# Attention scores on the two row halves of TensorE, with filler behind the strips

## The chip, the cores and the metric

The kernel runs on one core of a Trainium2 chip. The metric is the device time of one execution in microseconds, and lower is better. Engines are TensorE (PE in the profile, PEld for its weight loads), VectorE (DVE), ScalarE (ACT), GpSimd (POOL) and SyncE (SP), whose queue issues the transfers.

## The reference

A gated cross-attention layer and a gated feed-forward layer, both with a residual. `x` and the context are (8, 256, 512), with 32 query heads of 16 and 8 key/value groups, so 4 query heads share a group.

```python
qh = (q @ Wq.T).reshape(N, S_, HEADS, HEAD_DIM).transpose(0, 2, 1, 3)
kh = (k @ Wk.T).reshape(N, S_, GROUPS, HEAD_DIM).transpose(0, 2, 1, 3)
vh = (v @ Wv.T).reshape(N, S_, GROUPS, HEAD_DIM).transpose(0, 2, 1, 3)
kh = jnp.repeat(kh, GROUP_HEADS, axis=1)
vh = jnp.repeat(vh, GROUP_HEADS, axis=1)
score = jnp.einsum('bhqd,bhkd->bhqk', qh, kh) / math.sqrt(HEAD_DIM)
attn = jax.nn.softmax(score, axis=-1)
out = jnp.einsum('bhqk,bhkd->bhqd', attn, vh)
...
x = x + jnp.tanh(g_xattn[0]) * _L0_xattn_ref(_layernorm(x, axis=-1), ctx_2048, ctx_2048, ...)
x = x + jnp.tanh(g_ffn[0]) * _L0_ffn_ref(_layernorm(x, axis=-1), ...)
```

The feed-forward layer is a shared gated block of 2048 and a routed one of 256, the latter scaled by the softmax weights of the top two of 8 router logits.

## The kernel before, in words

All is in float32; a product in the fast format is made of three, with each operand split into a high and a low part (`three`: low x high, high x low, high x high). Every engine has its own program, written out by hand, and semaphores couple them. So the order of the code on each engine is the order of the work.

The 2048 rows are 4 blocks of 512 tokens (two batches each). A block is 8 steps (`s`), each for one batch (`bb`) and one chunk of 8 heads (`c`), which are two groups of four heads. A step is 8 units (`u`). The first block and the last are written out, and the two in the middle are a loop over `t`. In step `n`:

- `sm_unit` (L1296) makes the scores of step `n + 2` with queries on the output's partitions: two matmuls of 256 columns in a bank. VectorE's `maximum` (L887) takes the maximum of each row. Two banks alternate, and a unit waits for the maximum of two units before.
- `mt_job` transposes the maxima, ScalarE negates them (`m_copy`), and `put_max` on SP's queue puts them as one more row under the queries.
- `st_unit` (L1306) makes the scores of step `n` again, transposed, with that row: one matmul of 512 columns. ScalarE takes the exponential (L740). `STB` are its two banks.
- `pv_unit` (L1316) multiplies values and exponentials, four heads side by side in 32 output columns each, in plain float32 (two records per matmul). VectorE transposes, divides and transposes back (`o_turn`, `inverse`, `divide`), and the result is split (`a_high`, `a_low`).

The score products have 65 and 66 rows of contraction: the query's high part, again its high part and its low part (16 rows each) against key high, low and high, zeros, and the row of maxima. To bring 8 heads of 16 values each to 16 partitions, queries and keys go through a scratch in DRAM: `write_q_high`, `write_q_low`, `write_k`, then `read_q` (L283, three transfers) and `read_k` (L295, three), all on SP's queue in code order.

Between the units TensorE runs *filler*: the output projection of the batch before (`f_part`), the next block's transposed input (`x_job`), its query projection (`q_part`) and its keys and values (`kv_part`), with `PJ`, banks 6 and 7, as their target. In some steps every unit or every second one has a filler part of three matmuls, in others half of the units have none. In the last block GpSimd, VectorE and ScalarE also prepare the input and the first weights of the feed-forward part, which follows in 36 rounds.

Of the kernel before, what the change touches and what calls it, by code (L numbers as in the profile page):

```python
# [9 lines left out]
P = 128  # L10
# [11 lines left out]
CONSTS = 2  # L22
SM = P // 2 + 1
MROW = SM
ST = MROW + 1
VW = 32
# [16 lines left out]
def build(nc, x, ctxT, wq, wk, wv, wfc, bfc, g_x, g_f, w_gu, w_dn, w_r, out):  # L43
    f32, f32r = mybir.dt.float32, mybir.dt.float32r
    ALU, ACT, AX = mybir.AluOpType, mybir.ActivationFunctionType, mybir.AxisListType
    q_scr = nc.dram_tensor("q_scr", (2, BLOCKS, CHUNKS, P, BLOCK), f32, kind="Internal").ap()
    k_scr = nc.dram_tensor("k_scr", (2, BLOCKS, P, BLOCK), f32, kind="Internal").ap()

    with ExitStack() as ctx:
# [21 lines left out]
        raw0 = sb("raw0", [P, 8, SLOT])  # L71

# [14 lines left out]
        q_st = sb("q_st", [P, CHUNKS, HC, S], f32r, att)  # L87
        k_st = sb("k_st", [P, 2, GROUPS, S], f32r, att)
        vT = sb("vT", [P, BLOCK], f32, att)
        wfc_h = sb("wfc_h", [P, DC, D], f32r, att)  # L90
# [4 lines left out]
        aT_h = sb("aT_h", [P, DC, S], f32r, att)  # L95
        aT_l = sb("aT_l", [P, DC, S], f32r, att)
# [6 lines left out]
        aT = sb("aT", [P, S], f32, att)  # L103
# [6 lines left out]
        def a_split(high, last_batch):  # L110

            if last_batch:
                part = qx_h if high else qx_l
                return part[:, :, :].rearrange("p a (b q) -> p (a b) q", q=S)
            return aT_h if high else aT_l


# [6 lines left out]
        w_h0 = sb("w_h0", [P, 7, SLOT], f32r)  # L124
        w_l0 = sb("w_l0", [P, 7, SLOT], f32r)
# [24 lines left out]
        STB, OTB, TPB, PJ = bank[2:4], bank[4], bank[5], bank[6:8]  # L150
# [13 lines left out]
        k_wr = sem("k_wr")  # L164
# [17 lines left out]
        sm_full, max_ok = sem("sm_full"), sem("max_ok")  # L182
        mt_tr, mt_cp = sem("mt_tr"), sem("mt_cp")
        st_full, exp_ok, pv_ok = sem("st_full"), sem("exp_ok"), sem("pv_ok")
# [19 lines left out]
        def sm_banks(n):  # L204

            return 4 if isinstance(n, int) and n < 2 else 2

        def x_bank(tb, j):

            return bank[j] if isinstance(tb, int) and tb == 0 else PJ[j % 2]  # L210

        def split_unit(s):

            return 5 if s in (3, 6, 7) else 4
# [44 lines left out]
        def _(sp):  # L259
            def r(ap):  # L260
                return ap.bitcast(f32)

            def load_cx(tb, c):

                if not (isinstance(tb, int) and tb == 0 and c < 2):
                    sp.wait_ge(cx_split, DC * tb + c - 1)
                sp.dma_start(cx_raw[:, c % 2, :], ctxT[tb, c, :, :]).then_inc(in_cx[c % 2], 16)

            def write_q_high(tb, oc):
                sp.wait_ge(q_hi, CHUNKS * tb + oc + 1)  # L270
# [1420 lines left out]
```

## Time and profile before

| | us |
|---|---|
| median of 3 runs (lowest, highest) | 951.04 (948.07, 953.18) |
| profiled execution, whole | 952.46 |
| its span, first to last instruction | 950.7 |
| busy: TensorE, VectorE, GpSimd, ScalarE | 905.9, 646.8, 487.2, 343.8 |

The share of an engine is over the whole span, and the attention part and the feed-forward part have different loads, so the stretches have to be read apart. Matmuls are pipelined: a record of 0.39 us may follow the one before after 0.23 us, so starts are compared, not durations.

### The profile page before, as it was taken

Reading aid. Unit: us, or ns where it says so; the run is one execution under the profiler, and the core shown is the slowest. Engines: PE = TensorE matmul, PEld = TensorE weight load, DVE = VectorE, ACT = ScalarE, POOL = GpSimd, SP = SyncE. Lnnn points to the kernel's source line nnn. Section 1 sums busy time; section 2 is a strip of 40 time slices with the busy share of each in tenths; the row PEclk is TensorE's granted clock in tenths of the full one; section 3 lists DMA queues with packets and bytes.
Section 4 is the critical chain, followed back from the end, with each engine's and each line's share of the span. In section 5 each row is a group of like instructions: output and inputs, shape, how many; then the busy total and the mean of one; then the engine's idle time right before and its main releaser. Section 6 shows DMA issues by size and latency. Waiting matters only on the chain.

```text
span 950.7 us, 14873 instructions
## 1 busy us (share of the span) xinstructions
PE 905.9 (95%) x4896; PEld 701.5 (74%) x4896; DVE 646.8 (68%) x1083; ACT 343.8 (36%) x637; POOL 487.2 (51%) x485
## 2 busy tenths in 40 slices
PE   4688999998999999999999999999999999999998
PEld 3566666675677666688888888887688888888887
DVE  6577887877877887576665665656865656566566
ACT  5165556555655577322111221225312211222112
POOL 4201301300130269888666876664679666786650
PEclk9778999999999999999999999999999999999999
DMA  7863334334443420311211212111312111111102
GB/s 272 166 167 70 94 101 85 88 77 95 85 104 78 91 38 17 99 38 64 67 44 44 66 44 66 44 46 45 117 61 67 45 44 55 55 56 54 44 1 88
DMA packets 42346, 70.83 MB, mean 75 GB/s; under 512 B 5312, under 2 KB 21184, under 8 KB 42048
## 3 DMA queue, kind: packets, MB, share of 16 engines
q1 hardware_dynamic: 42304, 70.29, 27.6%
q8 instruction: 24, 0.39, 0.2%
q14 instruction: 18, 0.15, 0.1%
HBM read 55.33 MB, written 14.68 MB: 74 GB/s over the span
## 4 chain that ended last, share of the span: by engine, by line
PE 71%; issue 17%; DVE 4%; DMA 3%; POOL 2%; ACT 2%; SPq 0%; POOLq 0%; DVEq 0%; ACTq 0%
PE bank L1241 21%; PE bank L1242 20%; PE bank L1243 20%; PE bank L1316 3%; PE bank L1296 3%; PE bank L1306 3%; PE bank L1246 1%; POOL xa L461 1%; DMA q_scr<-qx_l 1%; DMA q_st<-q_scr 1%; POOL cx_l L430 1%; PE bank L1565 1%; DMA wfc_raw<-wfc 1%; DVE mcol L887 1%; DVE x_l L1206 1%
## 5 line engine op out<-in xcount | busy, mean ns | idle before, releaser
L887 DVE TENSOR_REDUCE mcol<-bank 128x2 f32<-128x512 f32 x256 | 169.9, 678 | 53.1 <-PE bank L1296 52.2
L1241 PE MATMUL bank<-x_l,w_h 128*128 128x512 f32 x504 | 197.3, 391 | 2.7 <-DVE u L1077 2.5
L740 ACT ACTIVATE probs<-bank 128x512 f32<-128x512 f32 x256 | 150.4, 594 | 126.6 <-PE bank L1306 125.5
L1243 PE MATMUL bank<-x_h,w_h 128*128 128x512 f32 x504 | 196.2, 389 | 0.0
L1242 PE MATMUL bank<-x_h,w_l 128*128 128x512 f32 x504 | 196.1, 389 | 0.0
L595 ACT ACTIVATE hT_h<-bank 128x512 fp32r<-128x512 f32 x72 | 43.2, 600 | 360.4 <-DVE bank L1179 351.4
L551 POOL TENSOR_TENSOR w_l<-raw,w_h 128x512 fp32r<-128x512 f32 (+1 forms) x144 | 162.3, 1159 | 2.9
L1089 DVE SCALAR_TENSOR_TENSOR xa<-bank,tgf,xa 128x512 f32<-128x512 f32 x128 | 96.1, 751 | 77.7 <-PE bank L1243 77.6
L1296 PE MATMUL bank<-k_st,q_st 65*128 65x256 f32 x512 | 114.7, 313 | 15.9 <-DMA q_st<-q_scr 10.8
L1296 PEld LDWEIGHTS bank<-k_st,q_st 65*128 65x128 f32 x512 | 93.5, 202 | 47.7 <-DVE mcol L887 16.6
L430 POOL TENSOR_TENSOR cx_l<-cx_raw,cx_h 128x512 fp32r<-128x512 f32 x12 | 15.6, 1299 | 198.9 <-ACT cx_h L595 198.9
L1241 PEld LDWEIGHTS bank<-x_l,w_h 128*128 128x128 f32 x504 | 94.6, 188 | 25.9 <-DVE u L1077 3.7
L1241 PE MATMUL bank<-dn_l,hT_h 128*128 128x512 f32 x288 | 112.1, 389 | 1.7 <-issue 1.7
L1242 PE MATMUL bank<-dn_h,hT_l 128*128 128x512 f32 x288 | 112.0, 389 | 0.0
L1243 PE MATMUL bank<-dn_h,hT_h 128*128 128x512 f32 x288 | 112.0, 389 | 0.0
L1243 PEld LDWEIGHTS bank<-x_h,w_h 128*128 128x128 f32 x504 | 94.6, 188 | 19.9
L1242 PEld LDWEIGHTS bank<-x_h,w_l 128*128 128x128 f32 x504 | 94.6, 188 | 19.2
L1306 PE MATMUL bank<-q_st,k_st 66*128 66x512 f32 x256 | 102.5, 404 | 1.8 <-ACT probs L740 1.8
L1077 DVE TENSOR_TENSOR u<-bank,r 128x512 f32<-128x512 f32 x72 | 49.8, 691 | 68.5 <-PE bank L1243 68.5
L560 POOL CAST dn_h<-dnraw 128x512 fp32r<-128x512 f32 x36 | 22.1, 613 | 111.8 <-PE bank L1243 92.4
L548 POOL CAST w_h<-raw 128x1792 fp32r<-128x1792 f32 x36 | 63.7, 1769 | 29.5 <-DVE x_l L1206 18.0
L1316 PE MATMUL bank<-probs,vals 128*32 128x256 f32 x1024 | 70.7, 395 | 0.0
(148 smaller groups left out, 1371.8 us busy)
## 6 DMA issues: line engine op xcount, KB each, us to landing
raw<-w_gu SPq DMA_DIRECT2D x36, 512.0 KB, 3.3
q_st<-q_scr SPq DMA_DIRECT2D x96, 128.0 KB, 3.8
dnraw<-w_dn SPq DMA_DIRECT2D x36, 256.0 KB, 2.7
xa<-x SPq DMA_DIRECT2D x4, 1024.0 KB, 7.9
cx_raw<-ctxT SPq DMA_DIRECT2D x16, 256.0 KB, 3.6
q_scr<-qx_h SPq DMA_DIRECT2D x16, 256.0 KB, 2.1
q_scr<-qx_l SPq DMA_DIRECT2D x16, 256.0 KB, 2.3
out<-xa SPq DMA_DIRECT2D x16, 256.0 KB, 2.0
```

The source lines that it names most:

```text
L548: g.tensor_copy(w_h[f][:, :, :], raw[f][:, 0:7, :]).then_inc(gu_hi, 1)
L551: last = g.tensor_tensor(w_l[f][:, part, :], raw[f][:, part, :], w_h[f][:, part, :].bitcast(f32), ALU.subtract)
L740: nc.scalar.activation(probs[:, p, 2 * (u % 2):2 * (u % 2) + 2, :], STB[u % 2][:, :].rearrange("p (r q) -> p r q", r=2), ACT.Exp, scale=fl ...
L887: v.tensor_reduce(mcol[:, par, at:at + 2], bank[u % sm_banks(n)][:, :].rearrange("p (r k) -> p r k", r=2), AX.X, ALU.max).then_inc(max_ok, 1)
L1077: return v.tensor_tensor(out, psum[:, :], part[:, :], ALU.add)
L1089: v.scalar_tensor_tensor(tile, source[:, :], scale, tile, ALU.mult, ALU.add).then_inc(acc_ok, 1)
L1241: mm(out, a_h, b_l, start=start, stop=False, skip_group_check=onto)
L1242: mm(out, a_l, b_h, start=False, stop=False, skip_group_check=onto)
L1243: return mm(out, a_h, b_h, start=False, stop=stop, skip_group_check=onto)
L1296: last = mm(bank[u % banks][:, j * S:(j + 1) * S], q_st[0:SM, c, h, qt * P:(qt + 1) * P], k_st[0:SM, bb, 2 * c + g2, :], start=True, stop= ...
L1306: mm(STB[u % 2][:, :], k_st[0:ST, bb, 2 * c + g2, kt * P:(kt + 1) * P], q_st[0:ST, c, h:h + 2, :], start=True, stop=True).then_inc(st_full, 1)
L1316: last = mm(OTB[32 * r:32 * r + VW, g2 * S:(g2 + 1) * S], vals[:, bb, kt, 2 * c + g2, :], probs[:, p, r, :], start=kt == 0, stop=kt == 1)
```

## The change

Each group of four heads now has a row half of its own: of the two groups of a chunk, one stands on partitions 0 to 63 and the other on 64 to 127, in 48 rows (49 with the maxima) instead of 65 and 66. `q_st` and `k_st` become half as long. The units are taken in pairs (`sm_pair`, `st_pair`), the same product for both groups, one on each row half, into two banks. The maxima have three banks (0, 1 and 5) in the middle of the kernel. Bank 5 is free because the transposed maxima share bank 4 with the values' products. The order of the units is by keys first and then by group.

In the scratch a query's high and low row lie side by side (`(BLOCKS, CHUNKS, P, 2, BLOCK)`). A read is four transfers instead of three, two for each row half, still with pieces of 1 KB, and it waits for the values' products (`pv_ok`) instead of the scores. The keys' high part is written twice and the low part to a scratch of its own, and their read is four transfers too.

Filler is put behind the pair of scores, and behind the values where they follow, and is spread over nearly all pairs. The output projection has two sets of split inputs (`aT_h0`, `aT_h1`), and one bank where two took turns. GpSimd no longer clears the query tile, and `w_h0`, `w_l0` lie apart from the attention's memory.

```diff
-CONSTS = 2
-SM = P // 2 + 1
+CONSTS = 1
+SM = 3 * DH
+ROWS = P // 2
...
-        def sm_banks(n):
-
-            return 4 if isinstance(n, int) and n < 2 else 2
+        def sm_bank(n, s, u):
+
+            return bank[u % 4] if isinstance(n, int) and n < 2 else bank[(0, 1, 5)[(UNITS * s + u) % 3]]
...
+            def scored(n):
+
+                sp.wait_ge(pv_ok, 4 * n)
...
+            def read_q(tb, bb, c, n, fresh):
+
+
+                if not fresh:
+                    scored(n)
+                sp.wait_ge(q_wr[c], 32 * (tb + 1))
+                for e in range(2):
+                    at, rows, tok = e * ROWS, slice(e * ROWS, (e + 1) * ROWS), slice(bb * S, (bb + 1) * S)
+                    sp.dma_start(r(q_st[at:at + 2 * DH, c, :, :]),
+                                 q_scr[tb, c, rows, :, tok].rearrange("(h d) a q -> (d a) h q", d=DH)).then_inc(q_rd[c], 16)
+                    sp.dma_start(r(q_st[at + 2 * DH:at + 3 * DH, c, :, :]),
+                                 q_scr[tb, c, rows, 0, tok].rearrange("(h d) q -> d h q", d=DH)).then_inc(q_rd[c], 16)
...
-            g.memset(q_st[0:SM, :, :, :].bitcast(f32), 0.0).then_inc(consts, 1)
...
-                mm(STB[u % 2][:, :], k_st[0:ST, bb, 2 * c + g2, kt * P:(kt + 1) * P], q_st[0:ST, c, h:h + 2, :],
-                   start=True, stop=True).then_inc(st_full, 1)
+            def sm_pair(n, s, v, bb, c):
+
+
+
+                qt, half = v // 2, v % 2
+                if isinstance(n, int) and n < 2:
+                    if UNITS * n + 2 * v >= 4:
+                        pe.wait_ge(max_ok, UNITS * n + 2 * v - 2)
+                else:
+                    pe.wait_ge(max_ok, UNITS * n + 2 * v - (0 if s == 0 and v == 0 else 1))
                 for j in range(2):
-                    h = g2 * RH + half * 2 + j
-                    last = mm(bank[u % banks][:, j * S:(j + 1) * S], q_st[0:SM, c, h, qt * P:(qt + 1) * P],
-                              k_st[0:SM, bb, 2 * c + g2, :], start=True, stop=True)
-                last.then_inc(sm_full, 1)
+                    for e in range(2):
+                        rows = slice(e * ROWS, e * ROWS + SM)
+                        last = mm(sm_bank(n, s, 2 * v + e)[:, j * S:(j + 1) * S],
+                                  q_st[rows, c, 2 * half + j, qt * P:(qt + 1) * P], k_st[rows, bb, c, :],
+                                  start=True, stop=True)
+                        if j == 1:
+                            last.then_inc(sm_full[e], 1)
+
+            def st_pair(n, v, bb, c):
+
+                kt, half = v // 2, v % 2
+                if isinstance(n, int) and n == 0 and v == 0:
+                    pe.wait_ge(max_ok, 2 * UNITS)
+                else:
+                    pe.wait_ge(exp_ok, UNITS * n + 2 * v)
+                for e in range(2):
+                    rows = slice(e * ROWS, e * ROWS + ST)
+                    mm(STB[e][:, :], k_st[rows, bb, c, kt * P:(kt + 1) * P], q_st[rows, c, 2 * half:2 * half + 2, :],
+                       start=True, stop=True).then_inc(st_full[e], 1)
...
+                        if s == 4 and v == 0:
+                            pe.wait_ge(v_cp, nx + 1)
+                            q_part(nx, 0, 0)
+                        if s == 4 and v == 1:
+                            q_part(nx, 0, 1)
+                            q_part(nx, 0, 2)
```

On TensorE, in the loop, the fifth step before (`s == 4`), units 2 and 3 and the start of unit 4, stood without filler between its scores:

```order
L1296 MATMUL bank0<-k_st,q_st 128x256 [waits max_ok]
L1296 MATMUL bank0<-k_st,q_st 128x256
L1306 MATMUL bank2<-q_st,k_st 128x512 [waits exp_ok]
L1321 REGISTER_ALU [waits mt_cp]
L1246 MATMUL bank5<-ident,mcol 16x128 [waits max_ok]
L1293 REGISTER_ALU
L1296 MATMUL bank1<-k_st,q_st 128x256 [waits max_ok]
L1296 MATMUL bank1<-k_st,q_st 128x256
L1306 MATMUL bank3<-q_st,k_st 128x512 [waits exp_ok]
```

The second pair of the same step now (`v == 1`), with its scores in pairs of banks and two parts of the query projection behind them, begins so:

```order
L1296 MATMUL bank5<-k_st,q_st 128x256 [waits max_ok]
L1296 MATMUL bank0<-k_st,q_st 128x256
L1296 MATMUL bank5<-k_st,q_st 128x256
L1296 MATMUL bank0<-k_st,q_st 128x256
L1308 REGISTER_ALU
L1311 MATMUL bank2<-q_st,k_st 128x512 [waits exp_ok]
L1311 MATMUL bank3<-q_st,k_st 128x512
L1327 REGISTER_ALU [waits mt_cp]
L1241 MATMUL bank4<-ident,mcol 16x128 [waits ob_ok,max_ok]
L1236 MATMUL bank7<-xnT_l,wq_h 128x512
L1237 MATMUL bank7<-xnT_h,wq_l 128x512
L1238 MATMUL bank7<-xnT_h,wq_h 128x512
```

The two units' scores have become one run, the maxima are transposed to bank 4, and filler has moved up from the later units.

On SP's queue, in the first block, the read of the next block's first query chunk stood so before, in the sixth step (`s == 5`), with the row of maxima and the write of the second chunk behind it; the first chunk was written two steps earlier:

```order
L283 DMA q_st<-q_scr 16x8x256 [waits q_wr0,st_full]
L283 DMA q_st<-q_scr 16x8x256 x2
L300 DMA q_st<-mT 1x8x128 [waits mt_cp]
L300 DMA q_st<-mT 1x8x128
L271 DMA q_scr<-qx_h 128x512 [waits q_hi]
L275 DMA q_scr<-qx_l 128x512 [waits q_lo]
```

Now the write of that chunk is right ahead of its read:

```order
L280 DMA q_scr<-qx_h 128x512 [waits q_hi]
L280 DMA q_scr<-qx_l 128x512 [waits q_lo]
L297 DMA q_st<-q_scr 32x4x256 [waits q_wr0,pv_ok]
L299 DMA q_st<-q_scr 16x4x256
L297 DMA q_st<-q_scr 32x4x256
L299 DMA q_st<-q_scr 16x4x256
L319 DMA q_st<-mT 1x8x128 [waits mt_cp]
L319 DMA q_st<-mT 1x8x128
```

The write moved to the end of the fifth step, the read has a fourth transfer, and both stand ahead of the maxima.

## Rows read from the trace of the kernel before

**Rows 1.** The page: busy shares of the engines, and the chain by engine.
```profile
PE 905.9 (95%) x4896; PEld 701.5 (74%) x4896; DVE 646.8 (68%) x1083; ACT 343.8 (36%) x637; POOL 487.2 (51%) x485
...
PE 71%; issue 17%; DVE 4%; DMA 3%; POOL 2%; ACT 2%; SPq 0%; POOLq 0%; DVEq 0%; ACTq 0%
```

**Rows 2.** Stretches: start:end, length, busy time of each engine, clock, DMA share, GB/s.
```profile
54.70:141.30 86.60, 80.31 (x558) 56.62 (x557) 68.95 (x126) 50.35 (x100) 11.77 (x10) 0.94 0.44 105
141.30:231.50 90.20, 85.95 (x599) 60.39 (x597) 69.61 (x122) 51.06 (x101) 10.31 (x8) 0.96 0.39 86
231.50:316.70 85.20, 82.67 (x598) 58.59 (x597) 69.17 (x122) 50.98 (x101) 10.32 (x8) 1.00 0.42 90
316.70:389.30 72.60, 69.25 (x539) 45.59 (x537) 56.56 (x106) 49.40 (x97) 53.07 (x56) 1.00 0.26 53
389.30:950.70 561.40, 553.76 (x2490) 452.41 (x2486) 348.01 (x552) 124.94 (x215) 384.35 (x387) 1.00 0.17 55
```

**Rows 3.** Stretches, columns as in rows 2: four steps of the third block.
```profile
263.50:276.00 12.50, 12.18 (x84) 8.79 (x83) 9.77 (x15) 6.90 (x14) 6.02 (x5) 1.00 0.30 74
276.00:285.50 9.50, 9.27 (x71) 6.48 (x70) 7.45 (x14) 5.91 (x12) 1.73 (x2) 1.00 0.68 139
285.50:297.40 11.90, 11.90 (x84) 8.82 (x83) 8.63 (x15) 5.30 (x11) 0.00 (x0) 1.00 0.20 34
297.40:306.70 9.30, 9.22 (x71) 6.42 (x70) 7.74 (x15) 5.62 (x12) 0.00 (x0) 1.00 0.49 128
```

**Rows 4.** Timeline of TensorE: start, us, line, what.
```profile
197.14 0.40 PE L1242 MATMUL bank<-wfc_h,aT_l 128*128 128x512 f32 x1
197.38 0.39 PE L1243 MATMUL bank<-wfc_h,aT_h 128*128 128x512 f32 x1
197.60 0.40 PE L1296 MATMUL bank<-k_st,q_st 65*128 65x256 f32 x2
197.84 0.39 PE L1306 MATMUL bank<-q_st,k_st 66*128 66x512 f32 x1
198.16 1.07 PE L1316 MATMUL bank<-probs,vals 128*32 128x256 f32 x16
199.16 0.50 PE L1241 MATMUL bank<-wfc_l,aT_h 128*128 128x512 f32 x1
```

**Rows 5.** Who waited for whom, 54 to 389 us: total, times, longest.
```profile
PEld bank L1296 <- DVE mcol L887: 16.6, 35, 0.8
...
PEld bank L1316 <- ACT probs L740: 3.5, 13, 0.4
```

**Rows 6.** Groups by line, 231.5 to 316.7: busy us, mean ns, idle before.
```profile
L887 DVE TENSOR_REDUCE mcol<-bank 128x2 f32<-128x512 f32 x65 | 43.6, 679 | 12.5 <-PE bank L1296 12.4
L740 ACT ACTIVATE probs<-bank 128x512 f32<-128x512 f32 x65 | 38.3, 595 | 32.9 <-PE bank L1306 32.7
...
L862 DVE TENSOR_TENSOR xnT_l<-bank,xnT_h 128x512 fp32r<-128x512 f32 x4 | 2.7, 685 | 0.0
...
L905 DVE BATCH_NORM_STATS2 stats<-xa x4 | 2.7, 674 | 0.0
```

**Rows 7.** Timeline of SP's queue, a query read in the second block.
```profile
214.68 1.30 SPq L283 DMA_DIRECT2D q_st<-q_scr  x3
```

**Rows 8.** The page: DMA issues, KB each, us from issue to landing.
```profile
q_st<-q_scr SPq DMA_DIRECT2D x96, 128.0 KB, 3.8
...
q_scr<-qx_l SPq DMA_DIRECT2D x16, 256.0 KB, 2.3
```

**Rows 9.** Timeline of TensorE in the second block.
```profile
219.69 0.50 PE L1296 MATMUL bank<-k_st,q_st 65*128 65x256 f32 x2 [2.20 <-DMA q_st<-q_scr]
...
221.56 1.93 PE L1316 MATMUL bank<-probs,vals 128*32 128x256 f32 x16
```

**Rows 10.** Timeline of GpSimd at the start.
```profile
2.05 6.92 POOL L444 MEMSET q_st<- 65x8192 f32 x1
```

**Rows 11.** Timeline of GpSimd in the last block.
```profile
339.08 0.73 POOL L499 TENSOR_TENSOR xs<-xs 128x256 f32<-128x256 f32 x1 [15.54 <-ACT xs L595]
...
380.30 4.71 POOL L551 TENSOR_TENSOR w_l<-raw,w_h 128x512 fp32r<-128x512 f32 x4
```

More of the change, by code:

```diff
@@ L108, in build @@
         att.close()
[L110 to L115, printed above, removed]
+        a_split = {True: (aT_h0, aT_h1), False: (aT_l0, aT_l1)}
         pflat = probs[:, :, :, :].rearrange("p a r s -> p (a r s)")
@@ L338, in body @@
                     n = STEPS * t + s
-                    if s + 3 < STEPS or not last and s != 6:
+                    if s + 3 < STEPS or not last:
                         e = s + 3
@@ new lines, in body @@
+                        if not first:
+                            if s in (1, 2) and u == 3:
+                                f_sum(t - 1, 1, s - 1)
+                            if s == 1 and u == 7:
+                                f_stats(t - 1, 0, 1)
+                            if s == 2 and u == 6:
+                                f_stats(t - 1, 1, 0)
+                            if s == 3 and u == 4:
+                                f_stats(t - 1, 1, 1)
+                        if last:
+                            if (s, u) in ((5, 3), (6, 1)):
+                                f_sum(t, 0, s - 5)
+                            if (s, u) in ((6, 4), (7, 4)):
+                                f_stats(t, 0, s - 6)
+                            if s == 0 and u == 0:
+                                dve.wait_ge(ln2_stats, HTILES)
+                                for i in range(HTILES):
+                                    aggregate(1, i, ln2_var)
+                            if s == 0 and u == 5:
+                                norm2_rows(0, 0, HTILES)
+                            continue
@@ L1476, in body @@
[L1476 to L1477 removed]
+                                pe.wait_ge(f_add, TILES * t - 2)
+                            x_job(nx, 0)
+                        if s == 0 and v == 3:
+                            pe.wait_ge(x_lo, TILES * nx + 1)
+                            x_job(nx, 1)
+                        if s == 1 and v in (1, 3):
+                            pe.wait_ge(x_lo, TILES * nx + 2 + v // 2)
+                            x_job(nx, 2 + v // 2)
@@ new lines, in body @@
+                        if s == 2 and v == 0:
+                            pe.wait_ge(x_lo, TILES * nx + 4)
+                            vt_job(t, 1)
+                        if s == 2 and v == 1:
+                            pe.wait_ge(vt_cp, 2 * t + 2)
+                            kv_part(nx, 0, 0)
+                        if s == 2 and v == 2:
+                            if not first:
+                                pe.wait_ge(f_add, TILES * t)
+                            kv_part(nx, 1, 0)
```

553 lines of the change are left out of this document (266 added, 287 removed).

## The prediction

> **What bounds the kernel now.** I read the page first. TensorE is busy for 95% of the span and holds most of the chain that ended last [rows 1]. A share over the whole span says nothing about one stage, so the stretches come next [rows 2]. The program has two parts: the attention with its start, to 389.3 us, and the feed-forward part, 561.4 us. The diff leaves the products of the second part alone, so its time is kept. In the attention part the three blocks of eight steps took 86.6, 90.2 and 85.2 us and the last one 72.6 us. Their clocks are 0.94, 0.96, 1.00 and 1.00.
>
> The block from 231.5 us is the clean one, and I read it step by step [rows 3]. TensorE is busy for 82.7 of 85.2 us, VectorE for 69.2, ScalarE for 51.0. So TensorE sets the pace, and VectorE is the next engine, 16 us below it. The step from 285.5 to 297.4 us has no TensorE idle time at all. It serves to calibrate prices.
>
> **Prices from the rows.** Inside a run of 128-row work one 512-column matmul follows another every 0.235 us, two 256-column score matmuls take 0.24 us, and a 66-row score matmul is due its slot of 0.23 us [rows 4]. The values matmuls (128*32) come as 16 records in 1.07 us. The last is about 0.40 long, so a round of four records starts every (1.07 - 0.40) / 3 = 0.22 us, and four rounds are 0.88 us. They begin at 198.16 where the next slot was due at 198.07: 0.09 us. Their last round frees the array at 198.16 + 0.88 = 199.04. The next filler matmul is written at 199.16 but is 0.50 long in place of 0.39, so it works from 199.27: a return to the full array costs 0.23 us, of which 0.11 is its weight load laid bare. From 198.07 to 199.27 one group of values matmuls costs 1.20 us.
>
> A step before is therefore 8 units x (0.24 + 0.23) = 3.76, two groups of values 2.40, one transposition of the maxima 0.10: 6.26 us. A block has 120 filler matmuls (48 for the queries, 24 for keys and values, 48 for the output), which at 0.235 are 28.2 us, and 20 transpositions at about 0.1, 2 us. That gives 8 x 6.26 + 30.2 = 80.3 us. Check: a step with 24 filler matmuls gives 6.26 + 5.64 = 11.9, and the calibration step took 11.9 [rows 3]. The clean block took 85.2, so 4.9 us are waits; over the attention part weight loads of the scores waited 16.6 us for maxima and those of the values 3.5 us for exponentials [rows 5].
>
> **The change part by part.**
> *Scores on row halves.* Each score product has 48 or 49 rows and stands on one half of the rows, and the two of a pair go to two banks. No row of the trace has two row tiles at work. The nearest are the values matmuls, four column tiles side by side, whose 16 records cost four rounds [rows 4]. I take the same for two row halves: four 256-column matmuls 0.24 us and two 512-column ones 0.23 us, a burst of 0.47 us for what took 0.94. Bounds: 0.47 (full overlap) and 0.94 (none). A step has four bursts, which saves 1.88 us.
>
> *The switches this buys.* Every burst now leaves the full array. Entry: 0.09 as for the values, and the 128-column weight load laid bare as on the return, 0.11: 0.20 us. Return to the filler: 0.23. Behind two of the four bursts stand the values, whose own entry (0.09) and return (0.23) were paid before. Entries are 4 x 0.20 and returns of bursts with no values behind them 2 x 0.23: 1.26 us. Bounds of an entry: 0.09 and 0.32 (a whole round trip). So a step without filler becomes 6.26 - 1.88 + 1.26 = 5.64 us. A block becomes 8 x 5.64 + 30.2 = 75.3 us of TensorE, 5.0 less. The gain is small beside what halving the scores suggests, because two thirds of it is paid back in switches. The balance is even when each of the four bursts costs 0.16 us more than I took.
>
> *Filler spread over pairs.* Before, whole runs of units had no filler and others three matmuls each. In the clean block the steps with 24 filler matmuls take 12.5 and 11.9 us, and those with 12 of them 9.5 and 9.3 [rows 3]. After, the counts by step are 9, 12, 15, 12, 18, 18, 18, 18 and nearly every pair has three or six. TensorE then needs 8.7, 9.4, 9.3, 8.5, and four times 9.9 us. VectorE does the same operations, 69.2 us a block, but its extra ones crowd in the second step (two splits of the transposed input, one sum, one statistics). The block has 17 such extra operations of about 0.68 us [rows 6], 11.8 us in all, which leaves (69.2 - 11.8) / 8 = 7.2 us as the base of a step, and four of them make that step 10.0 us. Taking the larger engine in each step adds 0.6 us there and little elsewhere, so the floor of a block is 76 us.
>
> *Waits that come.* With three banks a score pair waits for the maximum of the first unit of the pair before. Between two pairs TensorE has about 2.4 us of its own work, and this maximum takes 679 ns [rows 6], unless VectorE lags. The score pair for the exponentials waits for both exponentials of the pair before, 1.2 us of ScalarE at 595 ns each [rows 6] behind the 0.39 us of the matmul [rows 4], again inside 2.4 us. The small single waits on the one projection bank, where a transposition waits for the split before it, I take at 0.3 to 0.8 us, some three per block. Together with VectorE's lag I leave 4 us of waits per block, against 4.9 before. A block is then 80 us.
>
> *Queues and transfers.* SP now issues four transfers per read where it issued three, at some 0.43 us each [rows 7], with the same 384 KB (a transfer lands 3.8 us after its issue [rows 8]). They also begin later, after the values of the step before and not after its scores. A read issued at 214.68 fed scores at 219.69, 5.0 us [rows 7, 9]. With one issue more and the later start it ends near 7.5 us of a step of 9.8, which covers it. Tight is one place: the first query chunk of the next block is split at the end of the fifth step, written (2.3 us to landing [rows 8], twice 0.4 us to issue) and read in the sixth. I get the last landing within a microsecond of its use at the seventh. Behind that read stands the row of maxima on the same queue, which is due at the same time. I cost it at nothing. If its cover is gone it is 1 to 3 us in each of three blocks. The third write for the keys (256 KB) has more than a step of cover. The clearing of the query tile by GpSimd, 6.92 us from 2.05, ends at 9.0 [rows 10], when the inputs have just landed, and the first scores are 30 us away, so it is worth nothing.
>
> *Block by block.* From 141.3 us: this block has a wait of 2.20 us for a query read, and behind it values matmuls 1.93 long in place of 1.07 [rows 9] in a block whose mean clock is 0.96 [rows 2]; with the fillers beside them some 1.5 us more. The new order writes that chunk earlier in the block. I take 81.5, a gain of 8.7. From 231.5 us: 80, gain 5.2. First block: its start is bound by loads that stay. Gain 4.6. Last block: six of eight steps have both score kinds, 6 x 0.62 = 3.7 less, and GpSimd limits it. It began its work on the feed-forward input at 339.08, 22.4 us into the block, and ended the first weight split at 385.01, 45.9 us later [rows 11], before the first feed-forward product at 389.3. With copies perhaps 1 us earlier that product can't start before 67 us into the block. So 69.6, gain 3.0. The sum is 4.6 + 8.7 + 5.2 + 3.0 = 21.5 us. The profiled execution took 952.46 us (span 950.7), which gives 931. The median of the three runs, 951.04, is 1.4 lower, so I predict **930 us**.
>
> One rule speaks against the full overlap. "TensorE: Matmul & The Clock Gate" of the Trainium skill, section on measured speedup against the span model, has four row tiles at 3.07 times, 77% of four. By that share a burst would be 0.61 us, which takes 4 x 0.14 x 30 steps = 17 us from the gain, an estimate that ends at 947, near rival E; no row here shows two row tiles.
>
> **The rivals.**
> *A, VectorE and ScalarE become the bound.* VectorE is at 69.2 of 76 us, 91%, and a pair waits for it as a pair. For it: maxima already held score weight loads for 16.6 us [rows 5]. Against it: the two engines have 2.4 us of cover per pair. Then only the 3.7 us of the bad stretch are won: 947 to 951. "TensorEngine Tiling (Array Packing)" of the Trainium skill, section PSUM Bottleneck, says that tiling speeds TensorE and not the emptying of its banks, which is this case; the rows show VectorE 16 us below TensorE before.
> *B, slower: the switches cost more than the overlap brings.* If entry and return are each 0.32 us, a step's switches are 4 x 0.32 + 2 x 0.32 = 1.92 plus 2 x 0.09 on the values' returns, 2.1 in place of 1.26. The step is then 0.2 us longer than before. If the entry of the values behind a burst costs another 0.1 twice, it is 0.4 us, 12.6 us over 30 steps, less the 3.7 us of the bad stretch: 960. It decides from 0.16 us per burst. Only one pair of switches is measured, and that on columns.
> *C, the halves run one after the other.* Then 1.26 us of switches come per step and nothing goes, 38 us in 30 steps, less some 8 us for the bad stretch and even filler: 981.
> *D, the waits go too.* The even filler leaves 1 us of waits per block and the last block reaches 67: gains 10, 14, 9 and 5.5, 38 us, 913.
> *E, partial overlap*: the burst ends a third of the way from 0.47 to 0.94, at 0.62 us, which costs 4 x 0.15 x 30 = 18 us of the gain: 948.
>
> **How the numbers follow.** Forecast (922 to 942) 0.55, D 0.12, A 0.12, B 0.11, E 0.06, C 0.04. A measurement of this kernel tells about 0.5% (4.8 us) from no change. The forecast and D are faster, of A and E a third is faster and most of the rest is the same, B and C are slower. That gives faster 0.73, same 0.11, slower 0.16. The range takes in D, the forecast, A and E: 912 to 953, with 0.84 of the chance.
>
> **What would show it.** Right: the middle blocks take 79 to 82 us; four 256-column score matmuls start as two near-simultaneous pairs about 0.12 us apart; a burst costs about 0.47 us and the entry 0.2; VectorE is busy for over 85% of a block; waits for maxima stay under 3 us a block; the feed-forward part stays at 561 us. Wrong: starts of the two halves 0.1 us apart or more (C); gaps over 0.3 us before each burst (B); TensorE idle for maxima or exponentials at most pairs (A); the first scores of the seventh step waiting for a query read; a low clock in the steady blocks, which would cost about as much as the 1.5 us seen at the one stretch each time.

## The result, and the profile after

The changed kernel takes 910.76 us (median of 10 runs, 908.45 to 913.83) and the kernel before, beside it on the same chip, 953.04 us (10 runs, 948.07 to 957.31). The ratio is 0.9558, 95% interval 0.9534 to 0.9583: 4.4% faster. The profiled execution took 913.03 us with a span of 911.3, against 952.46 and 950.7 before, so 39.4 us of span went. I had forecast 21.5 of them.

The page after has these shares, chain and issues, in the form of [rows 1] and [rows 8]:

```profile
PE 870.5 (96%) x4896; PEld 637.8 (70%) x4896; DVE 637.3 (70%) x1083; ACT 335.5 (37%) x637; POOL 480.6 (53%) x484
...
PE 87%; DVE 7%; issue 2%; ACT 2%; DMA 1%; SPq 1%; DVEq 0%; ACTq 0%
...
q_st<-q_scr SPq DMA_DIRECT2D x64, 128.0 KB, 2.6
...
q_st<-q_scr SPq DMA_DIRECT2D x64, 64.0 KB, 2.7
```

TensorE's part of the last chain rose from 71% to 87%, and "issue" and transfers fell from 20% to 3%. A query transfer lands 2.6 us after its issue where it took 3.8.

The stretches after, from the first block on, columns as in [rows 2], and then two steps of the third block, by their place in the program the first and the third of [rows 3]. The second and the fourth take 9.7 us each:

```profile
52.10:127.70 75.60, 71.75 (x559) 40.69 (x558) 65.31 (x124) 48.48 (x100) 11.74 (x10) 0.93 0.39 127
127.70:203.20 75.50, 74.41 (x600) 43.16 (x598) 66.83 (x122) 48.56 (x101) 10.47 (x8) 1.00 0.33 107
203.20:278.70 75.50, 74.41 (x600) 43.15 (x598) 66.86 (x122) 48.56 (x101) 10.46 (x8) 1.00 0.31 105
278.70:348.60 69.90, 63.64 (x539) 34.39 (x535) 56.38 (x107) 47.69 (x97) 52.23 (x55) 0.98 0.17 51
348.60:911.30 562.70, 555.25 (x2490) 452.75 (x2486) 348.00 (x552) 124.91 (x215) 385.36 (x388) 1.00 0.17 55
...
231.40:239.90 8.50, 8.24 (x75) 4.58 (x71) 8.43 (x15) 5.48 (x12) 7.69 (x6) 1.00 0.16 47
...
249.60:259.20 9.60, 9.60 (x79) 5.56 (x77) 7.83 (x15) 5.27 (x11) 0.00 (x0) 1.00 0.43 154
```

| stage | before [rows 2] | after | gain | forecast |
|---|---|---|---|---|
| start | 54.7 | 52.1 | 2.6 | 0 |
| first block | 86.6 | 75.6 | 11.0 | 4.6 |
| second | 90.2 | 75.5 | 14.7 | 8.7 |
| third | 85.2 | 75.5 | 9.7 | 5.2 |
| last | 72.6 | 69.9 | 2.7 | 3.0 |
| feed-forward | 561.4 | 562.7 | -1.3 | 0 |

The 1.3 us lost in the feed-forward part have a row of their own below. The blocks are what needs an explanation.

TensorE at two bursts of the third block, to be read beside [rows 4]:

```profile
205.11 0.39 PE L1238 MATMUL bank<-wfc_h,aT_h 128*128 128x512 f32 x1
205.43 0.51 PE L1296 MATMUL bank<-k_st,q_st 48*128 48x256 f32 x4
205.77 0.40 PE L1311 MATMUL bank<-q_st,k_st 49*128 49x512 f32 x2
206.10 0.28 PE L1241 MATMUL bank<-ident,mcol 128*16 128x128 f32 x1
206.14 0.48 PE L1236 MATMUL bank<-wfc_l,aT_h 128*128 128x512 f32 x1
...
207.79 0.39 PE L1311 MATMUL bank<-q_st,k_st 49*128 49x512 f32 x2
208.11 1.07 PE L1321 MATMUL bank<-probs,vals 128*32 128x256 f32 x16
209.12 0.50 PE L1236 MATMUL bank<-wfc_l,aT_h 128*128 128x512 f32 x1
```

The filler product at 205.11 makes the next slot due at 205.34. The four score matmuls start as two pairs, 2 to 4 ns apart within a pair. The pairs are written 0.22 us apart, not 0.12, but the records of the first are 0.38 long and those of the second 0.28, so the first works 0.10 later than it is written, from about 205.53, and 0.12 ahead of the second. That is an entry of 0.19 us. The two 512-column ones are at 205.77, 0.24 later, and their slot ends at 206.00. The burst costs 0.47 us, as the forecast had it. Behind it comes what the forecast hadn't seen: the small transposition of the maxima lies in the return, the gap that TensorE needs before it works on the full array again. The filler is written at 206.14 and, 0.08 longer than usual, works from 206.22. That is 0.22 us after the burst for a return and a transposition that I had put at 0.23 and 0.10 apart. Behind the values the return is 0.23, as taken.

Waits of TensorE from 52 to 350 us after, beside [rows 5]:

```profile
PEld bank L1296 <- DVE mcol L881: 22.1, 55, 2.1
...
PE bank L1296 <- DVE mcol L881: 4.6, 6, 1.8
```

Weight loads of the scores still wait for maxima, 22.1 us in place of 16.6. But a weight load can wait while the matmuls before it still work: in the third block the first group is 5.1 us, and the matmuls themselves never wait for a maximum, where those of the third block before did so for 1.9 us:

```profile
PE bank L1296 <- DVE mcol L887: 1.9, 6, 0.5
```

### The profile page after: what moved, and what is told of

The parts are those of the page before. It is cut to its first block, busy times and chain, and to the rows that moved or that the text cites. A ratio compares the mean times of both kernels' runs of the same rounds, so it can differ in the third digit from the quotient of the medians.

```text
span 911.3 us, 14826 instructions
## 1 busy us (share of the span) xinstructions
PE 870.5 (96%) x4896; PEld 637.8 (70%) x4896; DVE 637.3 (70%) x1083; ACT 335.5 (37%) x637; POOL 480.6 (53%) x484
## 4 chain that ended last, share of the span: by engine, by line
PE 87%; DVE 7%; issue 2%; ACT 2%; DMA 1%; SPq 1%; DVEq 0%; ACTq 0%
PE bank L1236 25%; PE bank L1238 23%; PE bank L1237 23%; PE bank L1321 6%; PE bank L1296 5%; PE bank L1311 3%; DVE mcol L881 3%; PE bank L1241 2%; PE bank L1618 1%; DVE x_l L1201 1%; DVE oB L986 1%; ACT probs L738 1%; DMA xa<-x 1%; DMA q_st<-q_scr 0%; DVE oN L996 0%
## 5 line engine op out<-in xcount | busy, mean ns | idle before, releaser
L881 DVE TENSOR_REDUCE mcol<-bank 128x2 f32<-128x512 f32 x256 | 165.6, 675 | 32.8 <-PE bank L1296 31.4
L738 ACT ACTIVATE probs<-bank 128x512 f32<-128x512 f32 x256 | 138.9, 595 | 95.6 <-PE bank L1311 95.0
L1072 DVE TENSOR_TENSOR u<-bank,r 128x512 f32<-128x512 f32 x72 | 49.8, 691 | 68.7 <-PE bank L1238 68.7
L1296 PEld LDWEIGHTS bank<-k_st,q_st 48*128 48x128 f32 x512 | 40.5, 196 | 53.7 <-issue 27.6
L1296 PE MATMUL bank<-k_st,q_st 48*128 48x256 f32 x512 | 67.3, 344 | 11.2 <-DVE mcol L881 7.3
L1072 DVE TENSOR_TENSOR c<-bank,u 128x512 f32<-128x512 f32 x72 | 49.4, 686 | 24.0 <-PE bank L1238 23.9
```

The lines of the kernel that those rows point to most:

```text
L738: nc.scalar.activation(probs[:, p, 2 * half:2 * half + 2, :], STB[e][:, :].rearrange("p (r q) -> p r q", r=2), ACT.Exp, scale=float(DH) ** ...
L881: v.tensor_reduce(at[:, :, qt], sm_bank(n, s, u)[:, :].rearrange("p (r k) -> p r k", r=2), AX.X, ALU.max).then_inc(max_ok, 1)
L1072: return v.tensor_tensor(out, psum[:, :], part[:, :], ALU.add)
L1296: last = mm(sm_bank(n, s, 2 * v + e)[:, j * S:(j + 1) * S], q_st[rows, c, 2 * half + j, qt * P:(qt + 1) * P], k_st[rows, bb, c, :], start= ...
```

## The experiments

Each is compared with the kernel before in runs beside it; "block" is from the first scores for the exponentials of one block to those of the next, and the third block is the one to compare, as it ran at full clock in all profiles but two (0.98 in experiment six, 0.95 in experiment ten).

**One: everything but the packing.**

```diff
-                        rows = slice(e * ROWS, e * ROWS + SM)
+                        rows = slice(0, ROWS + 1)
...
-                    rows = slice(e * ROWS, e * ROWS + ST)
+                    rows = slice(0, ROWS + 2)
```

> The changed kernel with its order of work, banks and transfers, but every score product takes rows 0 to 64 (or 65) of the full array, so no two score products can share it and there is no switch between row halves and the full array. GpSimd clears the query tile as before. The exponential's scale is 0.0001, and both groups of a pair read the first one's rows: the result is not the reference's, the count and size of instructions is the changed kernel's. Theory W (filler behind nearly every pair took the waits away): TensorE work of a middle block goes from 75.3 to 80.3 us and no waits come back, so the blocks take 80 to 81 us and the kernel 928 to 931 us. Rival P (the waits went because the packed scores gave slack): waits of about 5 us a block come back, blocks of 85 us, kernel 942 to 946 us. If the overlap brought nothing beyond its switches, the kernel stays at 911.

It took 931.6 us (4 runs, 927.64 to 935.62), ratio 0.9769 (0.9707 to 0.9831), span 925.9. Its third block, and the step that in after begins at 249.6 (its neighbours take 10.5 us, in after 9.7):

```profile
211.30:292.00 80.70, 80.61 (x598) 57.49 (x597) 66.77 (x122) 48.59 (x101) 10.35 (x8) 1.00 0.30 98
...
260.50:270.90 10.40, 10.40 (x77) 7.45 (x76) 7.68 (x14) 5.28 (x11) 0.00 (x0) 1.00 0.36 125
```

The same two kinds of score at the full array, up to the transposition behind them, take 214.56 - 213.63 = 0.93 us, against the 0.47 of the burst above:

```profile
213.63 0.64 PE L1297 MATMUL bank<-k_st,q_st 65*128 65x256 f32 x4
214.11 0.62 PE L1312 MATMUL bank<-q_st,k_st 66*128 66x512 f32 x2
214.56 0.27 PE L1242 MATMUL bank<-ident,mcol 128*16 128x128 f32 x1
```

This is the run that settles most, and it is on the side of theory W. With the old price of every score the block takes 80.7 us, and my sum of TensorE's work before was 80.3: of the waits of before, 4.9 us, all but about 0.4 are gone without any packing. The packing then takes 80.7 to 75.5, 5.2 us for the forecast 5.0. In the full steps it takes more, 0.8 us each (10.4 to 9.6, forecast 0.62; the transposition in the return is about 0.11 of the difference), which would be 6.4 in eight. So the work after is an estimated 73.9 (80.7 less 0.4 of waits less 6.4), and waits are up from 0.4 to about 1.6 us. By the steps they lie in the first half of the block, which has less filler (9 to 15 matmuls a step against 18) and where VectorE's extra operations stand; here is the second step after, with VectorE busy for 9.00 of 9.70 us:

```profile
212.00:221.70 9.70, 9.56 (x79) 5.71 (x79) 9.00 (x18) 8.09 (x17) 2.57 (x2) 1.00 0.16 50
```

**Two: the filler spread in the kernel before.**

```diff
-                        if s == 2 and u >= 4 and not last:
-                            q_part(nx, 0, part)
+                        if s == 2 and u % 2 and not last:
+                            q_part(nx, 0, u // 2)
...
-                        if s == 6 and u < 4 and not last:
+                        if s == 6 and u % 2 == 0 and not last:
```

> The kernel before with one thing moved: in the third, fifth, seventh and eighth step the four filler parts stand behind every second unit instead of behind four units in a row (with the copies and the split behind them two units later). Scores stay on the full array. Theory W: the waits of these steps, about 0.9 + 0.4 + 0.3 + 0.7 = 2.3 us a block over the TensorE work of their rows, go: 6 to 9 us faster in all, about 943. Rival P: no change, 950 to 953. If the later split of the queries delays their way through the scratch, it is slower, to 957.

950.64 us (10 runs, 948.11 to 954.27), ratio 0.996 (0.9936 to 0.9984). The third block took 85.0 us. Three of the four steps became 0.2 to 0.4 us shorter; the other, the fifth of the block, became about 1.0 longer by a wait of its own, since its first filler now came before VectorE had read the keys' product out of the same bank:

```profile
270.27 0.50 PE L1239 MATMUL bank<-wfc_l,aT_h 128*128 128x512 f32 x1 [1.15 <-DVE kx_l L860]
```

So filler spread in this way did not take the waits away: even without the wait of its own the block would be only 1.2 us shorter than 85.2, not 4.9.

**Three and four: two banks for the maxima, and filler behind every second pair.**

```diff
-            return bank[u % 4] if isinstance(n, int) and n < 2 else bank[(0, 1, 5)[(UNITS * s + u) % 3]]
+            return bank[u % 4] if isinstance(n, int) and n < 2 else bank[u % 2]
```

> The changed kernel with two banks for the maxima in place of three: a pair of scores waits for both maxima of the pair before. Each maximum takes 0.68 us, so both end about 1.5 us behind their scores, and TensorE has 2.1 to 2.5 us of other work in between. Theory (cover of a pair is wide): at most 1 us a block, 911 to 915. Rival (the third bank carries VectorE's lag, which is largest where sums, splits and statistics stand between maxima): 3 to 6 us a block, 921 to 930.

```diff
+                        turns = (v,) if last else ((0, 1), (2, 3))[v // 2] if v % 2 else ()
+                        for w in turns:
+                            fill(t, first, last, s, w)
```

> The changed kernel with the filler of a pair moved behind the next one: the filler of the first pair stands behind the second, that of the third behind the fourth, in all but the last block. Two returns to the full array of 0.23 us each go per step, 3.7 us a block, 11 us in three. Theory W says the filler is also the cover of the waits: the second pair then comes 2.08 us after the first, where its exponentials end 2.03 us after it, and VectorE's lag has no room, so waits of 2 to 5 us a block come back and the kernel is at 905 to 915. Rival (cover is wide): the returns are won, 900.

Two banks: 919.4 us (4 runs, 916.97 to 921.3), ratio 0.9619 (0.9572 to 0.9667), blocks 75.9, 77.0 and 76.9. The third bank is worth 1.4 us in a steady block, between my theory (at most 1) and its rival (3 to 6); the rest of the 8.6 us between the medians is not in the blocks of the loop (in the profiles the last block took 72.2 for 69.9, the start 2.7 more). Filler behind every second pair: 911.85 us (4 runs, 910.87 to 912.3), ratio 0.9545 (0.9501 to 0.9589), blocks 76.4, 75.7 and 75.8, no different from after. What it saves in switches it pays back in waits, as its theory W had it: TensorE is idle for 3.1 us of its third block, in after for 1.1. The waits that the profile names are mostly those of the transposed maxima for VectorE to read bank 4, which they share with the values (0.5 us in after), and a pair of scores waits once for a maximum:

```profile
PE bank L1241 <- DVE oB L986: 2.3, 7, 0.8
...
236.65 0.50 PE L1296 MATMUL bank<-k_st,q_st 48*128 48x256 f32 x4 [0.38 <-DVE mcol L881]
```

**Five: only the first pair's filler moved behind the second.** The scores of the second pair then follow the first pair's values directly.

> The changed kernel with only the first pair's filler moved behind the second pair, and the transposition of the maxima behind that filler so that it does not wait for VectorE. One return of 0.23 us less per step, 5.5 us in three blocks. If filler is only work, 905 to 906. If it is cover for VectorE's lag, what is won comes back as waits for maxima or on the one projection bank, 909 to 912.

911.03 us (4 runs, 909.91 to 914.06), ratio 0.9574 (0.954 to 0.9608). Steady blocks 75.2, 0.3 shorter, which is 0.04 us a step for the 0.23 of the expectation. The time is that of the side on which waits come back, but waits are not what took it: TensorE's matmuls wait for 1.0 us in the third block, as in after. The prices of the switches are:

```profile
249.06 1.07 PE L1321 MATMUL bank<-probs,vals 128*32 128x256 f32 x16
250.06 0.50 PE L1296 MATMUL bank<-k_st,q_st 48*128 48x256 f32 x4
```

The values free the array at 249.06 + 0.88 = 249.94, and the scores work from 250.06 + 0.10 = 250.16. So the way from the values straight to the row halves costs 0.22 us and not the 0.09 of the way to the values. A return (0.23) and an entry (0.20) became one switch of 0.22, and the transposition, now behind filler, costs its 0.10 again: about 0.1 us is left in a full step.

**Six: the old scratch under the new kernel.** Four reads to alternate rows and two to adjacent ones, six issues for four.

```diff
-                    sp.dma_start(r(q_st[at:at + 2 * DH, c, :, :]),
-                                 q_scr[tb, c, rows, :, tok].rearrange("(h d) a q -> (d a) h q", d=DH)).then_inc(q_rd[c], 16)
+                    for part in range(2):
+                        sp.dma_start(r(q_st[at + part:at + 2 * DH:2, c, :, :]),
+                                     q_scr[part, tb, c, rows, tok].rearrange("(h d) q -> d h q", d=DH)).then_inc(q_rd[c], 16)
```

> The changed kernel with the scratch laid out as before (high and low rows of a query apart), read by six transfers of 16 partitions per step in place of two of 32 and two of 16; the rows that TensorE reads are the same. The reads of the changed kernel land in 2.6 us, those before in 3.8. If the read path has room in the steady blocks (a read is issued and landed within 6 of 9.7 us), the blocks stay at 75.5 us and only the start and the first block, where transfers crowd, get longer: 1 to 4 us, 912 to 916. If it is near its limit, two more issues of 0.43 us per step show as waits for query reads in every block, 5 us or more each: 925 and above.

938.7 us (4 runs, 934.84 to 941.02), ratio 0.9867 (0.9836 to 0.9898), blocks 81.9, 84.8 and 81.1: the second of the two outcomes. SP's queue, and the waits of TensorE's matmuls for transfers from 54 to 380 us:

```profile
244.00 1.51 SPq L298 DMA_DIRECT2D q_st<-q_scr  x2
245.60 0.54 SPq L300 DMA_DIRECT2D q_st<-q_scr  x1
246.32 1.37 SPq L298 DMA_DIRECT2D q_st<-q_scr  x2
247.78 0.53 SPq L300 DMA_DIRECT2D q_st<-q_scr  x1
...
249.63 1.47 SPq L320 DMA_DIRECT2D q_st<-mT  x2
...
PE bank L1312 <- DMA q_st<-mT: 7.8, 11, 1.6
PE bank L1297 <- DMA q_st<-q_scr: 6.3, 4, 2.7
```

In after the four issues of a read take 1.8 us, the first and the last here:

```profile
147.77 0.32 SPq L297 DMA_DIRECT2D q_st<-q_scr  x1
...
149.16 0.38 SPq L299 DMA_DIRECT2D q_st<-q_scr  x1
```

Here six take 4.3 us: an issue to every second partition takes 0.58 to 0.69 in place of 0.32, and one to 16 adjacent partitions 0.53 in place of 0.38. Behind them on the queue stands the row of maxima, and the scores for the exponentials wait for it. Each transfer still lands in 2.3 us: it is the issuing that is slow. The new scratch is what makes four-part reads affordable: 28 us by the medians of the two kernels.

**Seven to nine: the arrangement taken apart, on full rows.** `full_bunched` is experiment one with the filler of experiment four, `full_two` with the banks of experiment three, `full_two_bunched` with both. They stand below in the order `full_bunched`, `full_two_bunched`, `full_two`.

> The kernel with full-array scores (scale and rows as there, result not the reference's) and the filler bunched behind every second pair. TensorE's work is the same as in the full-array run, 80.7 us a block, and no return is saved, since nothing leaves the full array but the values. So what the blocks get longer by is the price of uneven filler alone: 2 to 4 us a block if filler is the cover, nothing if it is not.

> The same with two banks for the maxima in place of three. If the third bank and the even filler together are what took the 4.9 us of waits away, blocks are back at 84 to 86 us, near the 85.2 of the kernel before. If they stay at 81 to 82, the waits went by something else: the pairing, the places of the projections, or their banks.

> The changed kernel with every score on the full array (rows 0 to 64, scale 1e-4 in the exponential, its output is not the reference's) and two score banks that the units take in turn instead of three; filler evenly behind the units as in full_rows. It says what the third bank alone is worth where full_rows has 80.7 us per block. Theory B (the third bank is most of what the arrangement gave, 4.5 of 85.2): steady blocks 83 to 84.5, span 938 to 945. Rival E: what the two banks cost in the kernel with pairs holds here too, 1.4 us per block: blocks 82.1, span 931 to 935.

One execution each: 928.45, 954.82 and 942.76 us. Their stretches, the third block of the first, and the first and third of the other two (their second blocks take 83.5 and 82.7 us):

```profile
213.00:294.10 81.10, 81.10 (x597) 57.23 (x597) 66.39 (x122) 49.03 (x101) 10.33 (x8) 1.00 0.30 98
```

```profile
54.30:148.90 94.60, 91.26 (x559) 63.01 (x558) 65.69 (x124) 49.08 (x100) 11.60 (x10) 0.80 0.31 101
...
232.40:316.00 83.60, 81.08 (x599) 57.37 (x598) 66.93 (x122) 49.01 (x101) 10.31 (x8) 1.00 0.29 95
```

```profile
49.80:137.30 87.50, 84.95 (x558) 58.74 (x557) 65.75 (x124) 48.80 (x100) 11.62 (x10) 0.86 0.34 110
...
220.00:302.70 82.70, 81.71 (x598) 57.29 (x597) 67.01 (x122) 48.53 (x101) 10.35 (x8) 1.00 0.30 96
```

At full clock the third blocks go from 85.2 (before) to 83.6 (two banks, uneven filler), 82.7 (even filler), 80.7 (third bank) and 75.5 (packing): 1.6, 0.9, 2.0 and 5.2 us. In the other order the third bank comes first, 83.6 to 81.1, and even filler second, 81.1 to 80.7: 2.5 and 0.4 us. With neither, the block is 0.4 below the 84 to 86 that I expected. Theory B of the last run had the span (940.8), but only by a first block at a clock of 0.86; its steady blocks lie between B and E. The third bank is the largest part of the arrangement, not most of it.

**Ten and eleven: the transfers alone, in the kernel before.**

```diff
-    q_scr = nc.dram_tensor("q_scr", (2, BLOCKS, CHUNKS, P, BLOCK), f32, kind="Internal").ap()
+    q_scr = nc.dram_tensor("q_scr", (BLOCKS, CHUNKS, P, 2, BLOCK), f32, kind="Internal").ap()
...
-                for row, part in ((0, 0), (DH, 0), (2 * DH, 1)):
+                for g in range(2):
...
+                    sp.dma_start(r(q_st[0:2 * DH, c, heads, :]),
+                                 q_scr[tb, c, rows, :, tok].rearrange("(h d) a q -> (d a) h q", d=DH)).then_inc(q_rd[c], 16)
```

> The kernel before (four groups of heads, one score at a time, two score banks, filler as it was), with the scratch of after: queries' high and low rows alternate in it, the key's high rows are written twice and its low rows go to a tile of their own, and a read of one step's queries is two transfers to 32 partitions and one to 16, where it was three to 16. Three issues per read remain. Theory T (the transfers made the first two blocks and the start of before long, and after's short ones come from them): query reads land in about 2.6 us instead of 3.8, the waits for query reads (10.8 and 3.1 us over the four blocks) fall to under 6, the first two blocks (90.2 and about 88) come near the third's 85; 940 to 946 in all. Rival N: the scratch is of use only with the new packing, since the score bank and the vector engines set the steps of before; 949 to 953, blocks as before.

961.33 us (4 runs, 951.8 to 963.92), ratio 1.0115 (1.0043 to 1.0187). Its stretches, and ScalarE where the third block begins:

```profile
52.20:137.30 85.10, 79.06 (x559) 55.57 (x557) 68.23 (x126) 50.35 (x100) 11.77 (x10) 0.96 0.37 110
137.30:222.40 85.10, 82.73 (x598) 58.62 (x597) 69.25 (x122) 50.80 (x101) 10.29 (x8) 1.00 0.31 94
222.40:316.20 93.80, 86.03 (x599) 61.30 (x597) 69.51 (x122) 51.08 (x101) 10.29 (x8) 0.95 0.27 85
...
229.29 0.60 ACT L753 ACTIVATE probs<-bank 128x512 f32<-128x512 f32 x1 [6.55 <-issue]
```

Two blocks of 85.1 and then a hole: ScalarE stood for 6.55 us with nothing late that it waits for, and its step took 8.5 us longer. The profile is of the fastest of the four executions (951.8 us, the others 959.6 to 963.9), and what the others lost is not on record. To learn whether that is of the transfers, one wait was moved from ScalarE to VectorE:

```diff
-                    act.wait_ge(kl_wr, 16 * tb)
...
+                if not (isinstance(tb, int) and tb == 0):
+                    dve.wait_ge(kl_wr, 16 * tb)
```

> The kernel before with the scratch and the transfers of after, as in reads_before; the one difference to reads_before is that the wait for the write of the key's low rows stands on VectorE, ahead of the operation that makes the low rows, instead of on ScalarE. In reads_before ScalarE stood still for 6.55 us between two exponentials at 222.7, where nothing that it waits for was late and where its loop over the middle blocks turns back, and the step was 8.5 us longer for it, so that the profiled 951.8 would be some 943 without it. Theory F (the stall is ScalarE's fetch of its own program and depends on how its instructions lie): with one instruction fewer on ScalarE it goes away, third block 85 and 941 to 947 in all. Rival R (a transfer of the new scratch makes something late that ScalarE needs): the stall stays, 950 to 962.

949.58 us (10 runs, 942.89 to 952.63), ratio 0.9967 (0.9929 to 1.0005). The hole is gone:

```profile
50.40:140.50 90.10, 87.31 (x558) 61.54 (x557) 68.40 (x126) 50.79 (x100) 11.74 (x10) 0.85 0.34 104
140.50:228.60 88.10, 85.73 (x598) 60.36 (x597) 69.56 (x122) 50.80 (x101) 10.28 (x8) 0.96 0.29 91
228.60:313.90 85.30, 82.78 (x599) 58.70 (x597) 69.20 (x122) 51.05 (x101) 10.30 (x8) 1.00 0.30 93
```

That is the side of theory F on the stall, though not on the time (941 to 947): the transfers are the same and the stall is gone. The moved wait stands in the fourth step of a block and the stall stood ahead of the first, so it was not that wait itself; that it was the fetch of the program is not shown. On the time, rival N of the run above was right and theory T wrong: transfers land in 3.1 us here and within the blocks no query read holds TensorE's matmuls up, yet the kernel is 0.3% better, with an interval that reaches 1. Its third block stays at 85. In experiment two, with the old scratch, no query read holds them up either. The second block took 85.1 us at clock 1.00 and 88.1 at 0.96 in these two runs, and 90.2 at 0.96 in [rows 2].

## Why the prediction was wrong

*The packing: right in its prices.* Full overlap (burst 0.47), entry 0.19 for 0.20, return 0.23 where nothing lies in it. Rivals B, C and E fall with the first timeline above. That the whole came to 5.2 us a block for 5.0 is partly luck: TensorE's work fell by 6.4, and 1.2 us of waits came back beside it. "TensorE: Matmul & The Clock Gate" of the Trainium skill (section on measured speedup against the span model) has 3.07 times for four row tiles, 77% of four; with two of 48 or 49 rows here such a loss did not show. The same section of the Trainium skill has about 4 ns from tile to tile, and the 2 to 4 ns here agree.

*The step that failed: "Together with VectorE's lag I leave 4 us of waits per block, against 4.9 before."* With the old scores the new arrangement had 0.4 us of waits (80.7 for 80.3), with the packed ones about 1.6. The forecast for the third block was 75.3 of work, 0.7 for VectorE's full second step and 4 of waits; it was 73.9 and 1.6. So 3.1 of the 4.5 us missed are waits, and 1.4 are TensorE's own work, of which the transposition that lies in a return is about 0.9. The outcome is that of rival D, to which I had given 0.12, but not its cause: D named the even filler alone. I had worked out myself that TensorE has 2.4 us of its own work between two pairs and the maximum takes 0.68, then held back 4 us for a lag of VectorE with no sum behind it. Nor had I put a price on the third bank, which the runs put at 1.4 us (packed) and 2.0 to 2.5 (full rows), more than even filler (0.4 with three banks, 0.9 with two). What is left of the arrangement's 4.5 us, from 85.2 to 83.6, is shared by the pairs of units, the new places of the projections and of the transposed maxima, and the coarser filler of before; no run parts these.

*First and second block: the same miss, and their base.* They were forecast at 82.0 and 81.5 us and took 75.6 and 75.5, so 4.5 us of each miss are those of the third block. The remaining 1.5 of the second is what I had left standing there of "the bad stretch". The second and the third block of before are turns of one loop, and at full clock a turn takes 85.2 (85.1 in experiment ten), so some 5 of the 90.2 us were stretches at 1.2 GHz with the idle time ahead of them, in which the 2.20 us for a query read lie [rows 9]. Of the gain of 14.7 these are about 5.1, the arrangement 4.4 and the packing 5.2. The remaining 1.9 of the first block stay open: its clock was 0.94 before and is 0.93 after, so the clock is not it. Rows of before at the two low stretches of the second block, and ahead of them:

```profile
140.00:143.00 3.00, 2.45 (x18) 1.41 (x20) 3.00 (x6) 2.50 (x5) 0.00 (x0) 1.00 0.42 162
143.00:146.40 3.40, 3.40 (x22) 2.29 (x15) 1.65 (x4) 1.63 (x4) 0.00 (x0) 0.50 0.72 121
214.00:219.70 5.70, 3.50 (x31) 2.20 (x29) 4.40 (x9) 3.33 (x7) 0.00 (x0) 1.00 0.63 147
...
221.50:225.00 3.50, 3.50 (x21) 1.87 (x21) 1.92 (x3) 0.60 (x1) 0.00 (x0) 0.51 0.67 112
```

Ahead of each TensorE had idled, 0.55 of 3.0 us and 2.2 of 5.7. After has no low stretch from 70.9 to 313.2 us. The difference between 39.4 us in the profiles and 42.3 in the medians goes the same way: the executions of before have mean clocks from 0.966 (959.3 us) to 0.987 (943.8 us), those of after from 0.981 to 0.991.

*Queues: half right.* The "tight place" costs nothing in after; its matmuls waited once, 1.2 us, for a row of maxima in 300 us. Its price "if its cover is gone", 1 to 3 us in each of three blocks, was for one place in a block. With six slow issues in every step the blocks are 5.6 to 9.3 us longer, the 9.3 at a clock of 0.96, so the queue is nearer its limit than I had it. And that transfers would land sooner I had not considered; in the kernel before, experiments ten and eleven, it brought nothing clear of noise.

*The rest.* Last block 69.9 for 69.6. The clearing was worth nothing: GpSimd waited for the first variances until 9.24 us in after and 9.20 before. The 2.6 us of the start are not the change's: its end lies anywhere from 49.8 to 54.8 us in these kernels, and at 51.9 in experiment two, whose start is that of before. The feed-forward part lost 1.3 us, but not by the change. About halfway through products that the diff doesn't touch lies this stretch at 1.2 GHz. Six of the thirteen profiles have one such stretch in that part, and it takes 562.6 to 562.8 us in them; in the seven without it takes 561.3 to 561.5:

```profile
637.50:640.90 3.40, 3.40 (x15) 0.89 (x17) 2.35 (x4) 0.00 (x0) 3.40 (x3) 0.50 0.24 91
```

## What to carry to other kernels

Price the waits from the new order, not from the old total: here TensorE's own work between two uses of a bank was several times what the reader of that bank needs, and most of the wait went. Hold waits back step by step, where a sum shows the reader close to the pace, and not as a lump. Give each part of a rearrangement, here a third bank, a price of its own. Take a block's base from a stretch at full clock, and count the low stretches of the others as time that a denser kernel may get back. Two products with half the rows each cost one slot, but pay an entry and a return, 0.42 us together here; put something small that must run anyway into the return.

## What the runs showed of the hardware

- Two row halves of TensorE worked at once with no loss: four 256-column and two 512-column matmuls in 0.47 us, where full rows took 0.93.
- A switch from the values' column tiles straight to the row halves cost 0.22 us, hardly less than one from there to the full array (0.23), while the way into the column tiles cost 0.09.
- With the new scratch an issue on SP's queue took 0.32 us to 32 adjacent partitions and 0.38 to 16. With the old one under the same kernel it took 0.58 to 0.69 to every second partition and 0.53 to 16 adjacent ones, so the partitions alone don't set it. The transfers of the old one landed in 2.3 us.
- One stretch of 3.4 us at 1.2 GHz made the feed-forward part 1.3 us longer.
- ScalarE stood for 6.55 us in one kernel at the turn of its loop, and not in the one with a single wait fewer on it, at the same transfers. The medians are 961.33 and 949.58 us. That this was the fetch of its program is argued from the place; no row names it.
